# Causal attention in one core: the maximum pass masked by matmul and taken for two heads per instruction

### What does this kernel compute?

```python
q = (x @ wq).reshape(b, s, H, HD)          # b = 2, s = 1024, H = 32, HD = 16
k = (x @ wk).reshape(b, s, H, HD)
v = (x @ wv).reshape(b, s, H, HD)
q = _apply_rotary(q, cos, sin); k = _apply_rotary(k, cos, sin)
scores = jnp.einsum('bqhd,bkhd->bhqk', q, k) * scale
scores = jnp.where(causal[None, None], scores, jnp.finfo(scores.dtype).min)
probs = jax.nn.softmax(scores, axis=-1)
out = jnp.einsum('bhqk,bkhd->bqhd', probs, v).reshape(b, s, d)
return out @ wo
# ahead of it: three feed-forward blocks and a block-sparse projection; behind it: one feed-forward block
```

### What does the change do?

- A masked block of the maximum pass gets its causal part by one more 128x128 matmul into the bank, and DVE only reduces.
- Two heads share one ring slot of two banks and one DVE reduction; there are two such slots in place of three of one bank.
- The second pass runs all steps of the first half of the queries and then those of the second half, with one output bank in place of two; each value step stands one step behind its scores, the last of a group in the next group's turn.
- The negated maximum comes from one DVE reduction, and GpSimd (POOL) splits it into three parts. All outputs of a group are turned and divided in one step.

```diff
-        probs = [sb(f"probs{i}", [P, GH, S]) for i in range(2)]
+        probs = [sb(f"probs{i}", [P, GH, D]) for i in range(NPROB)]
...
-        scores = [ctx.enter_context(nc.psum_tensor(f"att_scores{i}", [P, D], F32)) for i in range(NBANK)]
-        ring = [ctx.enter_context(nc.psum_tensor(f"att_ring{i}", [P, D], F32)) for i in range(NBANK)]
-        o_bank = [ctx.enter_context(nc.psum_tensor(f"att_o{i}", [P, D], F32)) for i in range(2)]
+        triangle = sb("triangle", [P, 2, P], BF16)
+        scores = [ctx.enter_context(nc.psum_tensor(f"att_scores{i}", [P, D], F32)) for i in range(NSCORE)]
+        o_bank = ctx.enter_context(nc.psum_tensor("att_o", [P, D], F32))
+        ring = [ctx.enter_context(nc.psum_tensor(f"att_ring{i}", [P, 2, D], F32)) for i in range(NRING)]
...
-        UNITS = [(h, i, half) for h in range(GH) for i in range(QT) for half in range(1 + (i >= QT // 2))]
+        UNITS = [(hp, i, half) for hp in range(2) for i in range(QT) for half in range(1 + (i >= QT // 2))]
...
-        KEYED = [(j, h, half) for j in range(QT) for h in range(GH) for half in range(j // (QT // 2), 2)]
-        NK = len(KEYED)
+        STEPS = [(half, j) for half in range(2) for j in range(QT // 2 * (half + 1))]
...
-        LATENCY, PER_UNIT, O_WORK, O_AFTER, TURN_AFTER = 160, 70, 700, 1000, 800
+        LATENCY, PER_UNIT, O_WORK, O_AFTER, TURN_AFTER = 160, 150, 1000, 4000, 1800
...
+            for t, (half, j) in enumerate(STEPS):
+                a, z = queries(half, j)
+                diagonal = 100 * (a == j * P)
+                for hp in range(2):
+                    main.append((("score", t, hp), (z - a) * columns * 1.2 + diagonal))
+                if t or not is_first(G):
+                    a, z = queries(*STEPS[t - 1])
+                    main.append((("value", (t - 1) % NT), 4 * (z - a) * columns + 150))
...
-                h, i, half = u
+                hp, i, half = u
                 w = keys(i, half)
-                at_least(pe, ring_done, base + n - NBANK + 1)
-                nc.tensor.matmul(bank[:, 0:w], q_rows[buf][0:ROWS, h, i * P:(i + 1) * P],
-                                 k_rows[buf][0:ROWS, h, half * D:half * D + w], start=True, stop=True).then_inc(ring_ready, 1)
+                diagonal = (i * P) // D == half
+                at_least(pe, ring_done, base + n - NRING + 1)
+                for s in range(2):
+                    h = s * 2 + hp
+                    last = nc.tensor.matmul(bank[:, s, 0:w], q_rows[buf][0:ROWS, h, i * P:(i + 1) * P],
+                                            k_rows[buf][0:ROWS, h, half * D:half * D + w], start=True, stop=not diagonal)
+                    if diagonal:
+                        last = nc.tensor.matmul(bank[:, s, w - P:w], triangle[:, 0, :], ident_b[:], start=False, stop=True)
+                last.then_inc(ring_ready, 1)
...
-            def turn_o(base, n, bank, half, G1):
-
-                pe.wait_ge(o_copied, G1 * 2 + half + 1)
-                at_least(pe, ring_done, base + n - NBANK + 1)
-                for i in range(QT // 2):
-                    c = (half * (QT // 2) + i) * P
-                    last = nc.tensor.transpose(bank[:, i * P:(i + 1) * P], o_t[:, c:c + P], g.ident[:])
+            def turn_o(base, n, bank, G1):
+
+                pe.wait_ge(o_copied, G1 * 2 + 2)
+                at_least(pe, ring_done, base + n - NRING + 1)
+                for i in range(QT):
+                    half, c = divmod(i, QT // 2)
+                    last = nc.tensor.transpose(bank[:, half, c * P:(c + 1) * P], o_t[:, i * P:(i + 1) * P], g.ident[:])
...
-            def score(G, buf, n):
-
-                j, h, half = KEYED[n]
-                a, z = queries(j, half)
-                bank = scores[n % NBANK]
-                at_least(pe, exped, G * NK + n - NBANK + 1)
-                last = nc.tensor.matmul(bank[:, 0:z - a], k_rows[buf][0:ROWS + 3, h, j * P:(j + 1) * P],
-                                        q_rows[buf][0:ROWS + 3, h, a:z], start=True, stop=a != j * P)
-                if a == j * P:
-
-                    last = nc.tensor.matmul(bank[:, 0:P], causal[:], ident_b[:], start=False, stop=True)
-                last.then_inc(scored, 1)
-
-            def value(G, buf, j, half):
-
-                pe.wait_ge(exped, G * NK + keyed_until(j))
+            def score(G, buf, t, hp):
+
+                half, j = STEPS[t]
+                a, z = queries(half, j)
+                diagonal = a == j * P
+                banks = [scores[(t * GH + hp * 2 + s) % NSCORE] for s in range(2)]
+                for s in range(2):
+                    h = s * 2 + hp
+                    at_least(pe, exped, G * NK + (t * GH + hp * 2 + s) - NSCORE + 1)
+                    last = nc.tensor.matmul(banks[s][:, 0:z - a], k_rows[buf][0:ROWS + 3, h, j * P:(j + 1) * P],
+                                            q_rows[buf][0:ROWS + 3, h, a:z], start=True, stop=not diagonal)
+                    if diagonal:
+                        last = nc.tensor.matmul(banks[s][:, 0:P], triangle[:, 1, :], ident_b[:], start=False, stop=True)
+                    last.then_inc(scored, 1)
+
+            def value(G, buf, t):
+
+                half, j = STEPS[t]
+                pe.wait_ge(exped, G * NK + (t + 1) * GH)
+                if t == 0:
+                    pe.wait_ge(v_ready, G + 1)
                 if j == 0:
-                    pe.wait_ge(v_ready, G + 1)
-                    at_least(pe, o_copied, G * 2)
-                a, z = queries(j, half)
+                    at_least(pe, o_copied, G * 2 + half)
+                a, z = queries(half, j)
                 for h in range(GH):
-                    last = nc.tensor.matmul(o_bank[half][32 * h:32 * h + 32, a - half * D:z - half * D],
-                                            v_rows[buf][:, j, h, :], probs[j % 2][:, h, a:z],
+                    last = nc.tensor.matmul(o_bank[32 * h:32 * h + 32, a - half * D:z - half * D],
+                                            v_rows[buf][:, j, h, :], probs[t % NPROB][:, h, 0:z - a],
                                             start=(j == 0), stop=(j == (QT // 2 - 1 if half == 0 else QT - 1)),
                                             skip_group_check=True)
-                if half == 1:
-                    last.then_inc(valued, 1)
+                last.then_inc(valued, 1)
...
+                        t = what[1]
+                        if t == NT - 1:
+                            value(G - 1, (buf + NBUF - 1) % NBUF, t)
+                        else:
+                            value(G, buf, t)
...
-                for n, (j, h, half) in enumerate(KEYED):
-                    if n == 0 and not is_first(G):
+                for t, (half, j) in enumerate(STEPS):
+                    a, z = queries(half, j)
+                    at_least(act, valued, G * NT + t - NPROB + 1)
+                    for hp in range(2):
+                        for s in range(2):
+                            n = t * GH + hp * 2 + s
+                            act.wait_ge(scored, G * NK + n + 1)
+                            nc.scalar.activation(probs[t % NPROB][:, s * 2 + hp, 0:z - a], scores[n % NSCORE][:, 0:z - a], ACT.Exp,
+                                                 scale=float(HD) ** -0.5).then_inc(exped, 1)
+                    if t == 0 and not is_first(G):
                         copy_o(G - 1, 1)
-                    if (j, h) == (QT - 2, 0):
+                    if t == QT // 2:
                         copy_o(G, 0)
...
+            def split_neg(count):
+
+                pool.wait_ge(neg_whole, count)
+                nc.gpsimd.tensor_tensor(neg_parts[:, 0, :], neg[:], one[:], ALU.mult).then_inc(neg_high, 1)
+                pool.wait_ge(neg_high, count)
+                nc.gpsimd.tensor_tensor(neg_rest[:], neg[:], neg_parts[:, 0, :], ALU.subtract).then_inc(neg_left, 1)
+                pool.wait_ge(neg_left, count)
+                nc.gpsimd.tensor_tensor(neg_parts[:, 1, :], neg_rest[:], one[:], ALU.mult).then_inc(neg_middle, 1)
+                pool.wait_ge(neg_middle, count)
+                nc.gpsimd.tensor_tensor(neg_parts[:, 2, :], neg_rest[:], neg_parts[:, 1, :], ALU.subtract).then_inc(neg_ready, 1)
...
-                if (i * P) // D == half:
-
-                    dve.sem_inc(diagonals, 1)
-                    nc.vector.tensor_tensor_reduce(out=bank[:, 0:w], in0=bank[:, 0:w], in1=behind[:, D - w:D], scale=1.0,
-                                                   scalar=NEG, op0=ALU.add, op1=ALU.max,
-                                                   accum_out=part_max[:, h, i, half:half + 1]).then_inc(ring_done, 1)
-                else:
-                    nc.vector.tensor_reduce(part_max[:, h, i, half:half + 1], bank[:, 0:w], AX.X, ALU.max).then_inc(ring_done, 1)
-
-            def negate_step(k, base, n):
-
-
-                if k == 0:
-                    dve.wait_ge(ring_done, base + n)
```

(126 more changed lines are left out.)

84 lines of the change are left out of this document (40 added, 44 removed).

### What does the profiler show before the change?

One profiled execution on the slowest core, in us unless ns is written; L12 is line 12 of the kernel. 1 busy time (PEld: TensorE's weight loads), 2 busy tenths in 40 slices (PEclk: granted clock), 3 DMA queues, 4 the chain that ended last, 5 costly groups with the idle time before them and its releaser, 6 DMA issues. The chain is left out here.

```text
span 1211.5 us, 23591 instructions
## 1 busy us (share of the span) xinstructions
PE 1069.3 (88%) x6366; PEld 658.3 (54%) x6366; DVE 882.1 (73%) x2494; ACT 507.0 (42%) x1090; POOL 259.4 (21%) x352
## 2 busy tenths in 40 slices
PE   1788898888989999817999989989998999998998
PEld 1667676766767878602334434434443444436887
DVE  2888888889765666627888868878886888813575
ACT  1322213222112333301647656656665666683111
POOL 1233378333113666641000000000000000000021
PEclk7699999999998999955979989999998999999999
DMA  9400000000010232365233433321343334000012
GB/s 278 146 0 0 1 1 0 1 0 1 1 35 26 80 103 79 92 126 81 28 51 54 54 57 43 49 51 25 54 55 55 55 55 54 2 2 1 0 47 93
DMA packets 46053, 58.64 MB, mean 48 GB/s; under 512 B 12136, under 2 KB 24808, under 8 KB 45936
## 3 DMA queue, kind: packets, MB, share of 16 engines
q1 hardware_dynamic: 39360, 55.27, 22.3%
q10 hardware_dynamic: 6576, 1.99, 1.2%
HBM read 40.07 MB, written 16.78 MB: 47 GB/s over the span
## 5 line engine op out<-in xcount | busy, mean ns | idle before, releaser
L1201 ACT ACTIVATE att_probs<-att_scores 128x512 f32<-128x512 f32 (+3 forms) x768 | 328.5, 494 | 189.6 <-PE att_scores L1133 170.0
L1257 DVE CUSTOM_DVE_ANT_0 att_ring<-att_ring,att_behind 128x128 f32<-128x128 f32 (+3 forms) x512 | 248.5, 501 | 71.1 <-PE att_ring L1105 63.8
L1105 PE MATMUL att_ring<-att_k_rows,att_q_rows 96*128 96x512 bf16 (+3 forms) x768 | 236.0, 351 | 40.6 <-DMA att_k_rows<-k_parts 31.6
L1129 PE MATMUL att_scores<-att_q_rows,att_k_rows 99*128 99x512 bf16 (+3 forms) x768 | 230.9, 338 | 21.9 <-issue 11.9
L1261 DVE TENSOR_REDUCE att_part_max<-att_ring 128x1 f32<-128x512 f32 x256 | 175.9, 687 | 9.0 <-PE att_ring L1105 8.4
L1105 PEld LDWEIGHTS att_ring<-att_k_rows,att_q_rows 96*128 96x128 bf16 x768 | 67.0, 99 | 206.8 <-DVE att_part_max L1257 91.5
L1144 PE MATMUL att_o<-att_probs,att_v_rows 128*32 128x512 f32 (+3 forms) x1536 | 160.4, 497 | 0.0
L1129 PEld LDWEIGHTS att_scores<-att_q_rows,att_k_rows 99*128 99x128 bf16 x768 | 74.8, 99 | 86.2 <-ACT att_probs L1201 41.5
L1226 POOL COPY att_v_rows<-v_then_o 128x512 f32 (+1 forms) x16 | 9.8, 614 | 484.2 <-PE att_o L1144 484.1
L1133 PE MATMUL att_scores<-att_ident_b,att_causal 128*128 128x128 bf16 x512 | 109.7, 223 | 0.0
L371 PE MATMUL ffn_y_bank<-w_hi,ffn_xt_lo 128*128 128x512 f32 x192 | 80.3, 418 | 0.7 <-DVE x L547 0.4
(11 more groups left out here) (166 smaller groups left out, 1934.4 us busy)
## 6 DMA issues: line engine op xcount, KB each, us to landing
att_q_rows<-q_parts SPq DMA_DIRECT2D x96, 128.0 KB, 4.2
att_k_rows<-k_parts SPq DMA_DIRECT2D x90, 128.0 KB, 7.0
q_parts<-qkv_parts SPq DMA_DIRECT2D x48, 128.0 KB, 2.3
k_parts<-qkv_parts SPq DMA_DIRECT2D x48, 128.0 KB, 2.3
x<-in_L_attn_data SPq DMA_DIRECT2D x4, 1024.0 KB, 11.0
out<-x SPq DMA_DIRECT2D x16, 256.0 KB, 2.0
v_then_o<-in_L_ffn_W_base SPq DMA_DIRECT2D x1, 1024.0 KB, 6.6
mask_in<-in_L_attn_mask SPq DMA_DIRECT2D x1, 1024.0 KB, 9.2
```

The lines of the kernel that those rows point to most:

```text
L1105: nc.tensor.matmul(bank[:, 0:w], q_rows[buf][0:ROWS, h, i * P:(i + 1) * P], k_rows[buf][0:ROWS, h, half * D:half * D + w], start=True, sto ...
L1129: last = nc.tensor.matmul(bank[:, 0:z - a], k_rows[buf][0:ROWS + 3, h, j * P:(j + 1) * P], q_rows[buf][0:ROWS + 3, h, a:z], start=True, st ...
L1201: nc.scalar.activation(probs[j % 2][:, h, a:z], scores[n % NBANK][:, 0:z - a], ACT.Exp, scale=float(HD) ** -0.5).then_inc(exped, 1)
L1257: nc.vector.tensor_tensor_reduce(out=bank[:, 0:w], in0=bank[:, 0:w], in1=behind[:, D - w:D], scale=1.0, scalar=NEG, op0=ALU.add, op1=ALU.m ...
```

### How long did it take before?

| what | before |
|---|---|
| device time, median of 3 (range) | 1210.85 us (1210.39 to 1211.91) |
| span of the profiled execution | 1211.5 us |
| busy: PE, DVE, ACT, POOL | 1069.3, 882.1, 507.0, 259.4 us |
| attention alone, roughly | from 540 to 1080 us |
| busy from 750 to 800 us: PE, DVE, ACT | 48.67, 42.57, 34.54 us |
| busy from 800 to 850 us: PE, DVE, ACT | 45.08, 37.66, 29.25 us |

### What did the forecast say?

The TensorE-VectorE bank handover was taken to set the rhythm: about 5.2 less 2.9, or 2.3 us a group, 35 us over 15 groups, plus 2 to 4 us in the first maximum pass, gave 1173 us, range 1138 to 1210.

### What happened to the run time?

Run time went up by 3.3%.

The changed kernel took 1251.45 us (1249.85 to 1254.79); the kernel before 1211.38 us beside it. The ratio is 1.033, with an interval of 1.0308 to 1.0353: 40 us slower. The profiled execution spans 1252.9 us.

What follows compares the result with a forecast made beforehand.

Steps and rivals of the forecast that it cites:

- the stall between groups: Between groups of attention: value steps running one step late should take away part of this stall; no separate size given.
- the 33.0 us of a group: Attention's steady rhythm, 495.7 us from first to last of 16 row maxima; no engine was said to fill it.
- the bank-by-bank handover between TensorE and VectorE: Attention: TensorE filling banks in order for VectorE's reductions was said to set the rhythm; the change halves these handovers.
- half of 10.5 us of waits a group: Maximum pass: TensorE's loads wait about 10.5 us a group, nearly all for VectorE; about half was expected to go.
- The 48.0 us that I had read: Waiting of TensorE's loads for the maximum pass in 150 us, taken as about 10.5 us a group, part hidden.
- 5.2 us less waiting: Attention, each group: about 5.2 us claimed as the gain before 2.9 us for the added matmuls.
- The causal matmuls: Maximum pass on TensorE: 32 added a group, each holding it 0.09 us, so 2.9 us a group.
- my net gain: Attention: about 5.2 less 2.9, or 2.3 us a group; 35 us over 15 groups.
- VectorE's relief: Maximum reductions: 24 taking 21.0 us, 1.7 us less a group; fused negation and output steps about 1 us more.
- The first maximum pass: Ahead of the steady groups: a gain of 2 to 4 us, since VectorE alone sets this pass.
- The way to the other side that I named: Attention: load waits already hidden, TensorE sets the 33.0 us, 2.9 us more in 16 groups, 1257 us; slower: chance 0.15.

### Why was the prediction wrong?

I forecast 1173 us; it became 1251 us, slower where I had forecast faster.

- **The main cause is the new second pass**: scores in pairs, half by half, with one output bank and late value steps. I had counted it as a small gain, since late value steps should shorten the stall between groups, and had given its new order no price. On top of the causal matmuls alone (1221 us) it took the kernel to 1246 us, 25 of the 40 us lost; alone on the kernel before, with VectorE still masking, it took 1255 us. TensorE's work stayed within 0.3 us a group, and its waits rose from 2.9 to 4.2 us in a steady group, a little over half of that ahead of banks that VectorE reads and the rest ahead of those that ScalarE reads. Against the kernel before, waiting seems to have changed little, 4.8 us in place of 4.3; but the causal matmuls, which relieve VectorE, had brought it down to 2.9, and the rest of the change brought it up again.
- **What in the second pass costs so much** is known in part. Half-by-half steps with single scores made 18 of the 25 us (1239 us); the part of the pairs, 7 us, is inside its uncertainty. On the kernel before, pairs alone, with nothing else changed, took 1250 us. One output bank, late value steps and the costs by which `woven` places its blocks were not taken apart from the half-by-half order. The one large stall between groups in the traces is that at the loop's turn, which makes a group 6.5 us longer than a steady one before. With the new second pass alone it was still 6.0 us, so late value steps did not shorten it much; in the changed kernel it was 3.7 us.
- **The step that failed first** was that no engine fills the 33.0 us of a group, that the bank-by-bank handover between TensorE and VectorE sets the rhythm, and that half of 10.5 us of waits a group will go. I never added up TensorE. By its starts it had 27.6 us of work in a steady group of 31.9 us, so 4.3 us of waits (5.7 us in the mean, with the long groups) were all there was to win. The 48.0 us that I had read were waits of weight loads, most of them while earlier matmuls still ran: ahead of the matmuls of the maximum pass TensorE itself stood 1.8 us in a steady group, not 10.5. In place of 5.2 us less waiting, a steady group of the changed kernel had 0.5 us more, 4.8 us. Freeing VectorE of the mask alone, with no matmul in return, brought 1.2%.
- **The causal matmuls** were priced 2.9 us a group from one pair of starts, 0.09 us. Their common distance is 0.058 us, 1.86 us a group; taking them out was worth 1.8%, 22 us or 1.4 us a group, both in the old structure and in the changed one. Put alone into the kernel before, where they also relieve VectorE, they made 1.0061, so this part of the change was near to neutral, and my net gain had to come from the handovers.
- **VectorE's relief** came about as I had summed it. Its 24 reductions were to save 1.7 us a group, and by starts two heads at once save 0.06 us for each full pair, near the 0.075 us that I had taken; its busy time, which goes by listed durations, fell from 27.1 to 23.5 us a group. The part of it that comes from the mask was worth 1.2%; the part that comes from the two-head slots and fused steps bought nothing. With these added last, the kernel went from 1246 to 1251 us, inside the intervals. In the changed kernel the loads of the second pass waited 23.9 us of 150 for ScalarE, where it had been 8.0 us without the two-head slots. In the changed kernel without its causal matmuls (1233 us) VectorE was just as free, and the kernel still 1.5% over the one before.
- **The first maximum pass** was to gain 2 to 4 us, since VectorE sets it alone. From TensorE's first matmul there to the first negation it took 27.4 us in place of 24.8. With the causal matmuls in the old ring of three single banks it took 24.1 us, and in the changed kernel without them 26.5 us, so the two-head slots made it longer, by about 3 us. VectorE was busy 22.0 us there with its 24 reductions and idle 6.1 us for TensorE. With two slots TensorE fills one while the other is reduced, and its granted clock was 0.50 in that stretch, 1.2 GHz. That the half clock makes the filling too slow is read from the trace and was not tried.
- **The way to the other side that I named**, TensorE as the engine that sets the rhythm, with the loads' waits hidden already, was right on the loads. Its 1257 us are near the measured time in part by luck: it priced the causal matmuls at 46 us, and taking them out gave back 22 us. VectorE's relief from the mask had paid for two thirds of these, and the larger part of the 40 us came with the new second pass, which adds no work to TensorE but lets it wait.

### What carries over to other kernels?

Before you price a relief, add up the work of the engine that feeds all others by its starts; what is left of a period is all that better handovers can win. When one engine in fixed order feeds two others, moving any block of its order is a change of its own: price it by the wait of each consumer, and try it alone. That steps of short work for a consumer should alternate with long ones, so that its queue lasts through the blocks that serve the other, fits the traces; no run here tried it by itself.

### What did the runs show that I had not expected?

- The masking reduction with its accumulator read cost VectorE little more than a plain one: with plain ones in place of all 32 of a group, its busy time fell by 1.4 of 27.1 us.
- A 128-column matmul that the profile lists with 223 ns holds TensorE for 58 ns where the next is ready. The Trainium skill, Perfetto Trace Analysis, section Identifying the Most-Contended Engine, says that matmul busy time is no good measure of the distance to the roofline, because matmuls are pipelined; the traces agree that it is no measure of work: TensorE was 32.64 us busy in a group of 34.35 us in which, by starts, it had 29.7 us of work.
- The Trainium skill, Perfetto Trace Analysis, section Optimization Strategy, says that a gap which repeats can mean too few buffers for the next tile. The waits of 0.30 to 0.49 us at the fourth score of a step in the changed kernel, with three banks, fit that; no run here had a fourth bank.
- A tuned order is narrow: pairs of scores alone, with no work added and no bank fewer, cost 3.0%.
